# Source nodes of a graph kernel in three classes instead of four

## The chip, the cores and the metric

The kernel runs on one core of a Trainium2 chip. The metric is the device time of one execution in microseconds. Before the change it is 892.34 us, the median of three runs (891.32 to 893.25).

## What is computed

A graph has 3125 nodes of 16 features and 103,125 edges, sorted by destination, each with a source, a destination, 16 edge features and one of 90 types. Layer 0 adds up the features of each node's neighbours, puts them through two small linear layers, does this twice, takes a log-softmax, adds the input and normalises. Layer 1 is what matters here:

```python
h_src = h[src]
e = concat([h_src @ Ws.T, he @ Ws.T, h[dst] @ Ws.T]) @ Wa.T
msg = einsum('ei,eio->eo', h_src, W_rel[rel_type]) * e
h_out = segment_sum(msg, dst, num_segments=n_nodes)
x = layernorm(x + h_out)
```

So for every edge the row of its source node must be fetched, 16 features and one logit, 17 numbers (`FX`).

## The kernel before

Edges are cut into 806 tiles of 128. Two tiles (`G`) make a window, 13 windows (`CW`) a chunk, and there are 31 chunks (`WCHUNKS`). The stages: up to 38 us the edge lists are loaded, transposed and split into digits; up to some 290 us layer 0 runs on counts of neighbours; where a group of four matmuls of 200, 250, 300 and 300 columns (L1544) is closed by one of 25 (L1547); then node logits and tables are made (`node_logits`, `gather_tables`), and from about 306 us to 850 us the edge stage goes through the 31 chunks; a fold by node and the last normalisation end the kernel.

In a chunk, the source rows of the first seven windows (`QW`) are fetched by TensorE, those of the other six by GpSimd with indirect transfers (`gather_window_rows`, L632 to L641, 12 for each chunk).

TensorE's fetch is a product with one-hots. The 25 blocks of 128 nodes (`NC`) are dealt out to `KC` = 4 classes of `HC` = 7. A source number is split by 512: its remainder, 0 to 511, picks one of 4 x 128 one-hot rows; its quotient, 0 to 6, says which of the seven blocks it is. VectorE makes the one-hots, one instruction for each class and chunk (`source_one_hots`, L1361, 128 x 1792). TensorE multiplies, for each tile, 4 classes by 3 parts (the fp32 table is kept as three bf16 parts): 12 matmuls of 17 x 7 = 119 columns into one PSUM region (`gather_window`, L1698 to L1713). The result holds seven candidates for each number. VectorE multiplies them by a 0/1 selector (`mask`, L1391, two tiles at once, 238 elements), and adds the seven up (`pick_x`, L1396). The selector of a chunk is made at L1428.

The order of the work is written out by hand. TensorE's is `gather_and_sum` (L1744): in turn a gather block of this chunk (windows 3 to 6) or of the next (windows 0 to 2) and a `fill` (L1730, sums by type of the chunk before), with `sum_chunk` (L1740) once. Three PSUM banks hold gathered windows, and `GATHER_BEFORE` says whose mask frees a bank. VectorE's is `messages` (L1375): for w = 0 to 6 a mask, its sum, and between them the steps for the six windows that GpSimd fetched (scale L1400, factors L1406, weights L1413, two outer products L1419); the one-hots of the next chunk after windows `ONE_HOTS_AT`; then the same four steps for TensorE's seven windows, and the next chunk's type one-hots (L1370) and selectors. The scale step of GpSimd's windows stands between the first mask of a chunk and its sum.

SyncE loads two things for each chunk (`chunk_inputs`, L534): the remainders, spread to all partitions (L520), and 13 short rows of destination logits (L532), for which it waits until VectorE has ended the outer products of the chunk two before (L526). GpSimd waits for the first half of those outer products (L635).

In the first stage VectorE splits the source numbers: `src_digits` 0 and 1 (L984, L985), class `src_digits` 2 (L996), the remainder `rem_i` (L998); the type cast (L997) is waited for by TensorE (L1508), whose results lead to the flag (L1030) that starts layer 0.

Of the kernel before, what the change touches and what calls it, by code (L numbers as in the profile page):

```python
# [9 lines left out]
ALU = mybir.AluOpType  # L10
# [3 lines left out]
P = 128  # L14
# [25 lines left out]
NC = -(-NODES // P)  # L40
# [9 lines left out]
AHEAD = 3  # L50
FX = F + 1
QT, DT = QW * G, (CW - QW) * G
KC = 4
HC = -(-NC // KC)
NCP = KC * HC
LOW = (KC * P).bit_length() - 1
DSTS = NODES + W - 1
PAIR_SPANS = ((0, 8), (2, 12))
MCOLS = tuple(F * (b - a) for a, b in PAIR_SPANS)
# [11 lines left out]
TILES_A = GROUPS * GA  # L71
# [42 lines left out]
def build_gnn(nc, x, src, dst, attr, etype, eps1, w1a, b1a, w1b, b1b, eps2, w2a, b2a, w2b, b2b,  # L114
# [14 lines left out]
    with ctx:  # L129
        def sb(name, shape, dt=FP32):  # L130
            return ctx.enter_context(nc.sbuf_tensor(name, shape, dt))

        def sem(name):
            return ctx.enter_context(nc.semaphore(name))
# [7 lines left out]
        def carve(shape, dt=FP32):  # L142

            two = 2 if dt in (FP32, I32) else 1
            n = int(np.prod(shape[1:])) * two
            at = cursor[0]
            cursor[0] += -(-n // 16) * 16
            assert cursor[0] <= NC * DSTS_A, cursor[0]
            a = arena[0:shape[0], at:at + n]
            return a if dt == BF16 else a.bitcast(dt)  # L150
# [18 lines left out]

        lane = sb("lane", [P, KC + L])  # L170
        fold_cols = sb("fold_cols", [P, F])
# [48 lines left out]
        src_idx = carve([P, EDGE_COLS], I32)  # L220
# [15 lines left out]
        src_i, dst_i, type_i, rem_i = (ints[:, k] for k in range(4))  # L236
# [9 lines left out]
        src_digits = carve([P, 3 * TILES_A], I32).rearrange("p (k t) -> p k t", k=3)  # L246
# [31 lines left out]
        part = [carve([P, CH * 2 * F], BF16).rearrange("p (c f) -> p c f", c=CH) for _ in range(3)]  # L278
# [10 lines left out]
        cursor[0] = at_fast  # L289
        x2_parts = carve([P, KC * 3 * FX * HC], BF16).rearrange("p (k s f h) -> p k s f h", k=KC, s=3, f=FX)  # L290
        src_oh = carve([P, 2 * KC * QT * P], BF16).rearrange("p (k c e) -> p k c e", k=2, c=KC)
        pick = carve([P, QT * HC]).rearrange("p (t h) -> p t h", t=QT)
# [17 lines left out]
        PS = [ctx.enter_context(nc.psum_tensor(f"ps{k}", [P, 512], FP32)) for k in range(8)]  # L310
# [18 lines left out]
        s_rem = sem("remainders")  # L329
# [14 lines left out]
        s_int = sem("source_digit")  # L344
# [310 lines left out]
        def _(act):  # L655
# [192 lines left out]
            def sum_places(n):  # L848

                _, at = nc.values_load_multi_w_load_instructions(  # L850
                    first[0:1, bass.ds(n, 1), 0:CW].rearrange("a n w -> a (n w)"),
                    engines=(mybir.EngineType.Activation,), min_val=0, max_val=NODES - 1,
                    skip_runtime_bounds_check_because="the flag is up only for node numbers")
                return at
# [54 lines left out]
        def _(dve):  # L909
            count = [0]  # L910
            v = nc.vector
# [9 lines left out]
            def split_parts(to, of, rest, c0, c1):  # L921

                def then(ins):
# [47 lines left out]
            chain(v.tensor_reduce(worst[:, 1:2], slack, AX.XY, ALU.min))  # L971
            v.tensor_reduce(worst[:, 2:3], worst[:, 0:2], AX.X, ALU.min).then_inc(s_dmin, 1)

            dve.wait_ge(s_firstc, 1)
            pair_first = firsts.rearrange("p (g q) -> p g q", q=2)
            four = lambda t: t.rearrange("p (g q) -> p g q", q=GA)
# [11 lines left out]
                                   scalar=float(NC), in1=src_digits[:, 1, :].rearrange("p (n t) -> p n t", n=ACHUNKS),  # L988
                                   op0=ALU.mult, op1=ALU.add)
            by_tile = four(src_digits[:, 1, :])  # L990
            v.scalar_tensor_tensor(out=staged[:, 0, 2 * CA * GA + 1:], in0=tmp2[:, 1:CA], scalar=float(NC),
                                   in1=by_tile[:, 0:CA - 1, GA - 1], op0=ALU.mult, op1=ALU.add)
            v.scalar_tensor_tensor(out=staged[:, 1:, 2 * CA * GA:], in0=tmp2[:, CA:].rearrange("p (n w) -> p n w", w=CA),
                                   scalar=float(NC), in1=by_tile[:, CA - 1:GROUPS - 1, GA - 1].rearrange(
                                       "p (n w) -> p n w", w=CA), op0=ALU.mult, op1=ALU.add).then_inc(s_staged, 1)
            v.tensor_scalar(src_digits[:, 2, :], src_idx[:, 0:TILES_A], LOW, None, ALU.arith_shift_right).then_inc(s_int, 1)  # L996
            v.tensor_copy(raw3[TYPE], type_i).then_inc(s_row, 1)  # L997
            v.tensor_scalar(rem_i, src_i, KC * P - 1, None, ALU.bitwise_and).then_inc(s_rem, 1)  # L998

            dve.wait_ge(s_w, 16 * 19)  # L1000
            chain(v.tensor_scalar(eps[:, :], eps[:, :], 1.0, None, ALU.add))
# [221 lines left out]
            with dve.Else():  # L1223
# [6 lines left out]
                for k in range(4):  # L1230
                    last = v.tensor_tensor(kron[:, k, :].rearrange("p (l o) -> p l o", l=L),
                                           PS[2][:, 192 + k * F:192 + (k + 1) * F].rearrange(
                                               "p (a o) -> p a o", a=1).broadcast_to([P, L, F]),
                                           lane[:, KC:KC + L].rearrange("p (l a) -> p l a", a=1).broadcast_to([P, L, F]),
                                           ALU.mult)
# [119 lines left out]
            def source_one_hots(n, k, c):  # L1355

                if c == 0:
                    dve.wait_ge(s_bc[k], 8 * (n - k + 2))
                    if not isinstance(n, int) or n >= 2:
                        dve.wait_ge(s_g, (n - 1) * QW)  # L1360
                last = v.tensor_scalar(src_oh[:, k, c, :], spread_dig[:, k, :], lane[:, c:c + 1], None, ALU.is_equal)  # L1361
                if c == KC - 1:
                    last.then_inc(s_ohT, 1)
# [11 lines left out]
            def messages(n, k, ahead=True):  # L1375
# [58 lines left out]
                for w in range(QW):  # L1434
# [16 lines left out]
                    for c in range(KC):  # L1451
                        if ahead and ONE_HOTS_AT[c] == w:
                            source_one_hots(n + 1, 1 - k, c)
# [42 lines left out]
        def _(pe):  # L1496
            mm, tr = nc.tensor.matmul, nc.tensor.transpose
            pe.wait_ge(s_check, 16 * 3)
            row_of_first, of_next, of_wrap, of_group, of_pair = (check[:, k, :] for k in range(5))
            for g, (k, at, width) in enumerate(EDGE_T):  # L1500
# [6 lines left out]
                for q in range(width // P):  # L1507
                    last = tr(PS[g % 2][:, q * P:(q + 1) * P], raw[:, k, at + q * P:at + (q + 1) * P], ident[:, :])  # L1508
                last.then_inc(s_tr, 1)
                if g == 1:  # L1510
# [5 lines left out]
                       start=True, stop=True).then_inc(s_near, 1)  # L1516
# [5 lines left out]
            for k in range(3):  # L1522
                mm(PS[2][:, k * F:(k + 1) * F], wa_rep[:, k, :], ws_sb[:, :], start=True, stop=True)
            mm(PS[2][0:KS, 64:65], ws_rep.rearrange("o s i -> o (s i)"), wa_sb[:, 0:1],
               start=True, stop=True)
            w_all = w_lin.rearrange("i k o -> i (k o)")
            for k in range(2):
# [5 lines left out]
               start=True, stop=True).then_inc(s_t, 1)  # L1533
# [136 lines left out]
            for b in range(EDGE_BLOCKS):  # L1670
                last = tr(PS[b // 4][:, (b % 4) * P:(b % 4 + 1) * P], logit_raw[:, b * P:(b + 1) * P], ident[:, :])
# [26 lines left out]
            def gather_window(n, k, w):  # L1698

                b, before = GATHER_BANK[w], GATHER_BEFORE[w]  # L1700
                if w == 0:
                    pe.wait_ge(s_ohT, n + 1)
                if before < w:
                    pe.wait_ge(s_mask, n * QW + before + 1)
                elif not isinstance(n, int) or n >= 1:
                    pe.wait_ge(s_mask, (n - 1) * QW + before + 1)
                for q in range(G):
                    t = G * w + q
                    for i in range(KC * 3):
                        last = mm(PS[b][:, q * FX * HC:(q + 1) * FX * HC], src_oh[:, k, i // 3, t * P:(t + 1) * P],  # L1710
                                  x2_parts[:, i // 3, i % 3].rearrange("p f h -> p (f h)"),
                                  start=(i == 0), stop=(i == KC * 3 - 1))
                last.then_inc(s_g, 1)  # L1713

            def fill(n, k, i):
# [74 lines left out]

EDGE_COLS = EDGE_BLOCKS * P

ONE_HOTS_AT = (1, 4, 4, 5)
ATTR_EARLY = 1
ROWS_READY = 5
W_PARTS = (0, 1, 2, 0, 1, 0)
# [84 lines left out]
```

## Time and profile before

| what | value |
|---|---|
| runs | 892.34 us median (891.32 to 893.25) |
| the profiled execution | 889.62 us, of which the span of the trace is 887.6 us |
| TensorE matmul busy | 737.9 us, 83% |
| VectorE busy | 736.6 us, 83% |
| ScalarE busy | 440.7 us, 50% |
| GpSimd busy | 399.4 us, 45% |
| L1710, gather matmuls | 5208 of 128 x 119 |

Busy times are averages over stages with different limits, so the edge stage is read by itself: stretches of one chunk, then the instructions in order. In a timeline row the first number is the start, the second the time from the first start to the last end of the instructions merged there, then engine, line, operation, output and inputs, shape and count; what stands in brackets is the idle time of the engine before it and what ended that. "arena" is the memory that most tables share, so names there are told apart by line and shape.

### The profile page before, as it was taken

The numbers are of one execution on the slowest core, as the hardware profiler recorded it, in microseconds if no ns is written. First come the engines' busy times: TensorE is split into PE (matmuls) and PEld (weight loads), VectorE is DVE, ScalarE is ACT, GpSimd is POOL, SyncE is SP. The second block draws the span as 40 slices with busy tenths as digits, with TensorE's granted clock in tenths as the row PEclk, the third lists the DMA queues.
The fourth block names the chain that finished last, engine by engine and source line by source line (L and its number), as shares of the span: only waits on it lengthen the run. The fifth ranks groups of instructions, "written<-read, shape, count | busy, mean of one in ns | idle before, by whom it ended". The sixth has DMA issues, their size and how long they took to land.

```text
span 887.6 us, 27639 instructions
## 1 busy us (share of the span) xinstructions
PE 737.9 (83%) x9597; PEld 644.7 (73%) x9597; DVE 736.6 (83%) x1416; ACT 440.7 (50%) x1491; POOL 399.4 (45%) x380
## 2 busy tenths in 40 slices
PE   2366677677688328999999999999999999999993
PEld 2244444444433227999999999999999999999992
DVE  3899989999869819888898898899889889989941
ACT  2265666766623302355555555555555555555533
POOL 1300000000000377777767777776777777677200
PEclk9999999999989569999999999999999999999986
DMA  4000000000036120211111121121121111111100
GB/s 96 15 1 1 1 2 1 1 1 1 2 134 206 22 35 9 57 33 32 36 47 31 33 52 31 31 54 30 31 54 30 31 36 49 31 33 43 16 3 11
DMA packets 92037, 30.23 MB, mean 34 GB/s; under 512 B 77484, under 2 KB 86277, under 8 KB 91984
## 3 DMA queue, kind: packets, MB, share of 16 engines
q1 hardware_dynamic: 77800, 25.79, 11.2%
q0 software_dynamic: 11904, 3.26, 3.3%
q10 hardware_dynamic: 2280, 0.52, 0.3%
q8 instruction: 28, 0.46, 0.2%
q14 instruction: 25, 0.20, 0.1%
HBM read 28.76 MB, written 0.75 MB: 33 GB/s over the span
## 4 chain that ended last, share of the span: by engine, by line
PE 66%; DVE 21%; issue 5%; DMA 3%; ACT 2%; POOL 1%; ACTq 1%; DVEq 0%; SPq 0%; POOLq 0%
PE ps L1710 31%; PE ps L1730 23%; DVE window L1062 9%; PE ps L1740 4%; DVE window L1068 4%; PE ps L1544 4%; PE ps L1573 2%; DVE window L1098 2%; DVE window L1101 2%; POOL arena L638 1%; DMA arena<-x_tab,src_row 1%; PE ps L1775 1%; DVE window L1077 0%; DMA arena<-in_L_gnn_b2b 0%; DMA window<-in_edge_attr 0%
## 5 line engine op out<-in xcount | busy, mean ns | idle before, releaser
L638 POOL DMA_INDIRECT arena<-x_tab,src_row x372 | 389.3, 1047 | 407.5 <-DMA x_tab<-arena 270.7
L1710 PE MATMUL ps<-arena 128*128 128x119 bf16 x5208 | 322.8, 218 | 28.6 <-DVE arena L1391 20.0
L1710 PEld LDWEIGHTS ps<-arena 128*128 128x128 bf16 x5208 | 306.3, 99 | 37.4 <-DVE arena L1391 20.5
L1730 PE MATMUL ps<-arena 128*90 128x128 f32 (+1 forms) x1612 | 239.3, 291 | 0.0
L845 ACT COPY arena<-ps 90x384 f32<-90x384 f32 (+1 forms) x217 | 98.0, 451 | 223.0 <-PE ps L1730 215.9
L1730 PEld LDWEIGHTS ps<-arena 128*90 128x90 f32 x1612 | 191.6, 159 | 7.6 <-issue 7.6
L1544 PE MATMUL ps<-window 128*128 128x300 bf16 (+2 forms) x812 | 116.3, 287 | 61.0 <-DVE window L1068 60.7
L739 ACT CAST arena<-ps 128x500 f32 x203 | 121.4, 598 | 77.6 <-PE ps L1547 58.4
L1419 DVE TENSOR_TENSOR arena<-arena,ps 128x768 f32<-128x768 f32 (+1 forms) x124 | 136.6, 1122 | 1.1
L1062 DVE TENSOR_TENSOR window<-iota_hi,doubled 128x800 bf16<-128x800 f16 (+1 forms) x232 | 131.6, 627 | 0.3 <-PE ps L1547 0.3
L1544 PEld LDWEIGHTS ps<-window 128*128 128x128 bf16 x812 | 64.7, 100 | 92.0 <-DVE window L1068 71.5
L1391 DVE TENSOR_TENSOR arena<-ps,arena 128x238 f32<-128x238 f32 x217 | 87.2, 402 | 48.0 <-PE ps L1710 44.1
L862 ACT ACTIVATE arena<-ps,arena 128x1 f32 x403 | 105.0, 261 | 28.3 <-issue 3.9
L1396 DVE TENSOR_REDUCE arena<-arena 128x34 f32<-128x238 f32 x217 | 86.9, 400 | 6.4
L1361 DVE TENSOR_SCALAR arena<-arena,lane 128x1792 bf16<-128x1792 f16 x124 | 85.8, 714 | 0.0
L837 ACT CAST arena<-arena 128x2340 f32<-128x2340 bf16 x31 | 66.3, 2139 | 7.7 <-DVE arena L1370 7.7
L863 ACT COPY arena<-ps 128x11 f32 x403 | 64.3, 160 | 0.0
L1068 DVE TENSOR_TENSOR window<-iota_hi,doubled 128x2048 bf16<-128x2048 f16 (+1 forms) x58 | 62.7, 1081 | 0.0
L1740 PE MATMUL ps<-arena 90*32 90x156 f32 x992 | 40.8, 305 | 2.4 <-ACT arena L863 1.9
L1370 DVE TENSOR_TENSOR arena<-iota_hi,arena 128x2340 bf16<-128x2340 f16 x31 | 42.7, 1376 | 0.0
L1547 PE MATMUL ps<-window 128*128 128x25 bf16 x202 | 36.4, 180 | 0.0
L1740 PEld LDWEIGHTS ps<-arena 90*32 90x32 f32 x992 | 29.7, 111 | 6.8 <-ACT arena L845 2.2
(181 smaller groups left out, 396.8 us busy)
## 6 DMA issues: line engine op xcount, KB each, us to landing
arena<-rem_tab SPq DMA_DIRECT2D x31, 448.0 KB
arena<-b_tab SPq DMA_DIRECT2D x403, 6.0 KB
window<-in_edge_attr SPq DMA_DIRECT2D x12, 512.0 KB, 4.0
arena<-x_tab,src_row POOLq DMA_INDIRECT x372
arena<-in_dst SPq DMA_DIRECT2D x1, 384.0 KB
arena<-in_src SPq DMA_DIRECT2D x1, 384.0 KB
arena<-in_edge_type SPq DMA_DIRECT2D x1, 384.0 KB
arena<-const_check ACTq DMA_DIRECT2D x1, 320.0 KB, 4.1
```

Of the source, the lines that this page charges most:

```text
L638: pool.indirect_dma_start(x_rows[:, k, j, :], None, x2_tab, bass.IndirectOffsetOnAxis(ap=src_row[:, t:t + 1], axis=0),).then_inc(s_r3[k], 16)
L739: nc.scalar.copy(counts[:, :, bass.ds(at[j], WA)], PS[j % SLOTS_A][:, 0:WA * NC].rearrange("p (d c) -> p c d", c=NC)).then_inc(s_cop, 1)
L845: act.copy(by_type[:, k, :, a:b, :], PS[FILL_BANK[i]][0:RELS, 0:(b - a) * W * F].rearrange("r (w d i) -> r i w d", w=b - a, i=F)).then_inc ...
L862: nc.scalar.activation(sums[:, bass.ds(at, 1)], o[:, 0:1], ACT.Identity, bias=sums[:, bass.ds(at, 1)])
L1062: last = v.tensor_tensor(win_key[q][:, a:b, :].rearrange("p j (k w) -> p j k w", w=2), ruler(cols, b - a, d0 * NC), pairs(keys[:, a:b, q, ...
L1068: return v.tensor_tensor(win_lo[:, GA * a:GA * b, :].rearrange("p t (k w) -> p t k w", w=2), ruler(P, GA * (b - a)), pairs(doubled[:, k, G ...
L1391: v.tensor_tensor(picked[:, w % 2], g4, m4.broadcast_to([P, G, FX, HC]), ALU.mult).then_inc(s_mask, 1)
L1419: return v.tensor_tensor(outer[q][:, k, ws].rearrange("p w (d i) -> p w d i", i=F), got[:, :, q:q + 1, 0:F].broadcast_to([P, m, b - a, F]) ...
L1544: last = mm(slot[:, d0 * NC:d1 * NC], win_lo[:, GA * j + q, :], win_key[q][:, j, :], start=(q == 0), stop=(q == GA - 1 and g == 0), skip_g ...
L1710: last = mm(PS[b][:, q * FX * HC:(q + 1) * FX * HC], src_oh[:, k, i // 3, t * P:(t + 1) * P], x2_parts[:, i // 3, i % 3].rearrange("p f h ...
L1730: last = mm(PS[FILL_BANK[i]][0:RELS, at + d0 * F:at + d1 * F], type_f[:, k, G * j + q, :], outer[q][:, k, j, :], start=(q == 0), stop=(q = ...
L1740: last = mm(PS[OUT_BANK][h:h + 2 * F, 0:CW * W], w_out[:, i, :], by_type[:, k, i].rearrange("r w d -> r (w d)"), start=(i < 4), stop=(i >= ...
```

## The change

There are now three classes: block b of 128 nodes belongs to class b mod 3, with nine, eight and eight blocks (`BLOCKS`). A source number is split by 384. As that is no power of two, the quotient is made from the block number, times 43, shifted by 7; the remainder is the number less 384 times that. The remainder is made earlier in VectorE's order, in four chained instructions where there was one, and the class takes two instructions where there was one. A tile takes 3 x 3 = 9 matmuls: three of 17 x 9 = 153 columns and six of 17 x 8 = 136, the latter with a step of nine in the moving operand and in PSUM. The regions that VectorE reads grow from 17 x 7 to 17 x 9 numbers a tile. Three one-hots are made for each chunk.

```diff
-KC = 4
+KC = 3
 HC = -(-NC // KC)
 NCP = KC * HC
-LOW = (KC * P).bit_length() - 1
+BLOCKS = tuple(len(range(k, NC, KC)) for k in range(KC))
+THIRD = 43
+assert all(b * THIRD >> 7 == b // KC for b in range(NC))
...
             v.tensor_reduce(worst[:, 2:3], worst[:, 0:2], AX.X, ALU.min).then_inc(s_dmin, 1)

+            chain(v.tensor_scalar(rem_i, src_i, 7, None, ALU.arith_shift_right))
+            chain(v.tensor_scalar(rem_i, rem_i, float(THIRD), None, ALU.mult))
+            chain(v.tensor_scalar(rem_i, rem_i, 7, None, ALU.arith_shift_right))
+            v.scalar_tensor_tensor(out=rem_i, in0=rem_i, scalar=-float(KC * P), in1=src_i,
+                                   op0=ALU.mult, op1=ALU.add).then_inc(s_rem, 1)
             dve.wait_ge(s_firstc, 1)
...
-            v.tensor_scalar(src_digits[:, 2, :], src_idx[:, 0:TILES_A], LOW, None, ALU.arith_shift_right).then_inc(s_int, 1)
+            chain(v.tensor_scalar(src_digits[:, 2, :], src_digits[:, 1, :], float(THIRD), None, ALU.mult))
+            v.tensor_scalar(src_digits[:, 2, :], src_digits[:, 2, :], 7, None, ALU.arith_shift_right).then_inc(s_int, 1)
             v.tensor_copy(raw3[TYPE], type_i).then_inc(s_row, 1)
-            v.tensor_scalar(rem_i, src_i, KC * P - 1, None, ALU.bitwise_and).then_inc(s_rem, 1)
...
                 for q in range(G):
                     t = G * w + q
+                    o = PS[b][:, q * FX * HC:(q + 1) * FX * HC].rearrange("p (f h) -> p f h", h=HC)
                     for i in range(KC * 3):
-                        last = mm(PS[b][:, q * FX * HC:(q + 1) * FX * HC], src_oh[:, k, i // 3, t * P:(t + 1) * P],
-                                  x2_parts[:, i // 3, i % 3].rearrange("p f h -> p (f h)"),
-                                  start=(i == 0), stop=(i == KC * 3 - 1))
+                        c, part = divmod(i, 3)
+                        last = mm(o[:, :, 0:BLOCKS[c]], src_oh[:, k, c, t * P:(t + 1) * P],
+                                  x2_parts[:, c, part, :, 0:BLOCKS[c]],
+                                  start=(i == 0), stop=(i == KC * 3 - 1), skip_group_check=True)
                 last.then_inc(s_g, 1)
...
-ONE_HOTS_AT = (1, 4, 4, 5)
+ONE_HOTS_AT = (1, 4, 5)
```

## Rows read from the trace of the kernel before

**Rows 1.** The page: span, and the chain that ended last by line.

```profile
span 887.6 us, 27639 instructions
...
PE ps L1710 31%; PE ps L1730 23%; DVE window L1062 9%; PE ps L1740 4%; DVE window L1068 4%; PE ps L1544 4%; PE ps L1573 2%; DVE window L1098 2%; DVE window L1101 2%; POOL arena L638 1%; DMA arena<-x_tab,src_row 1%; PE ps L1775 1%; DVE window L1077 0%; DMA arena<-in_L_gnn_b2b 0%; DMA window<-in_edge_attr 0%
```

**Rows 2.** By stretch: us; PE, PEld, DVE, ACT, POOL busy; PEclk; DMA share; GB/s.

```profile
599.63:616.72 17.09, 17.09 (x256) 16.46 (x254) 15.19 (x31) 9.21 (x39) 11.64 (x13) 1.00 0.18 38
616.72:633.80 17.08, 17.08 (x256) 16.45 (x254) 15.19 (x32) 9.18 (x39) 12.76 (x13) 1.00 0.13 24
```

**Rows 3.** Timeline of TensorE in chunk 17: a gather block and the fill behind it.

```profile
626.32 1.48 PE L1710 MATMUL ps<-arena 128*128 128x119 bf16 x24
627.63 1.17 PE L1730 MATMUL ps<-arena 128*90 128x128 f32 x8
```

**Rows 4.** Timeline of TensorE early in layer 0: two starts of L1547.

```profile
50.33 0.18 PE L1547 MATMUL ps<-window 128*128 128x25 bf16 x1
...
50.80 0.18 PE L1547 MATMUL ps<-window 128*128 128x25 bf16 x1
```

**Rows 5.** Groups by line and shape, 400 to 850 us: count, busy, mean ns, idle.

```profile
L1391 DVE TENSOR_TENSOR arena<-ps,arena 128x238 f32<-128x238 f32 x185 | 74.4, 402 | 43.5 <-PE ps L1710 39.9
...
L1361 DVE TENSOR_SCALAR arena<-arena,lane 128x1792 bf16<-128x1792 f16 x103 | 71.9, 719 | 0.0
...
L1419 DVE TENSOR_TENSOR arena<-arena,ps 128x960 f32<-128x960 f32 x27 | 30.9, 1144 | 0.0
...
L1419 DVE TENSOR_TENSOR arena<-arena,ps 128x768 f32<-128x768 f32 x26 | 24.5, 944 | 0.0
```

**Rows 6.** Timeline of VectorE in chunk 17.

```profile
617.05 0.16 DVE L1400 TENSOR_TENSOR arena<-arena 128x12 f32<-128x12 f32 x1
...
623.19 0.41 DVE L1391 TENSOR_TENSOR arena<-ps,arena 128x238 f32<-128x238 f32 x1 [0.43 <-PE ps L1710]
...
623.95 1.27 DVE L1361 TENSOR_SCALAR arena<-arena,lane 128x1792 bf16<-128x1792 f16 x2
625.51 0.40 DVE L1391 TENSOR_TENSOR arena<-ps,arena 128x238 f32<-128x238 f32 x1 [0.29 <-PE ps L1710]
...
627.83 0.41 DVE L1391 TENSOR_TENSOR arena<-ps,arena 128x238 f32<-128x238 f32 x1 [0.69 <-PE ps L1710]
...
629.66 2.32 DVE L1419 TENSOR_TENSOR arena<-arena,ps 128x896 f32<-128x896 f32 x2
```

**Rows 7.** Timeline of VectorE when the edge stage starts: second masks of chunks 0 and 1.

```profile
330.42 0.39 DVE L1391 TENSOR_TENSOR arena<-ps,arena 128x238 f32<-128x238 f32 x1
...
345.51 0.40 DVE L1391 TENSOR_TENSOR arena<-ps,arena 128x238 f32<-128x238 f32 x1
```

**Rows 8.** Timelines and waits: destination logits of chunks 14, 0 and 1 (L532, L1400).

```profile
544.23 2.32 DVE L1419 TENSOR_TENSOR arena<-arena,ps 128x896 f32<-128x896 f32 x2
...
549.50 6.50 SPq L532 DMA_DIRECT2D arena<-b_tab  x13
...
566.16 0.17 DVE L1400 TENSOR_TENSOR arena<-arena 128x12 f32<-128x12 f32 x1 [0.30 <-DMA arena<-b_tab]
...
DVE arena L1400 <- DMA arena<-b_tab: 1.4, 3, 0.6
...
302.21 18.79 SPq L532 DMA_DIRECT2D arena<-b_tab  x26
```

**Rows 9.** Timeline of GpSimd: the first gather of a chunk.

```profile
605.94 0.94 POOL L638 DMA_INDIRECT arena<-x_tab,src_row  x1 [0.97 <-DVE arena L1419]
```

**Rows 10.** Timelines of VectorE and TensorE in the first stage.

```profile
20.01 1.00 DVE L977 TENSOR_TENSOR arena<-arena 128x812 f32<-128x812 f32 x1 [3.63 <-ACT arena L686]
...
26.73 0.57 DVE L996 TENSOR_SCALAR arena<-arena 128x812 int32<-128x812 int32 x1
...
28.41 2.31 DVE L998 TENSOR_SCALAR arena<-arena 128x896 int32<-128x896 int32 x1
28.54 1.75 PE L1508 MATMUL ps<-ident,arena 128*128 128x128 f32 x7 [7.61 <-DVE arena L997]
```

## The prediction

> **What bounds the kernel now.** I read the page first: the span and the chain that ended last, by line [rows 1]. The reader is to see that TensorE is named in two thirds of the chain, and that L1710, the gather by one-hot products which this change rewrites, has 31% of it alone. The second view is the table by stretch, over one chunk in the steady part of the edge stage [rows 2]: TensorE is busy for all of the 17.08 us at full granted clock (1.00, the 2.4 GHz level), while VectorE is busy for 15.19, and GpSimd for 12.76 beside the issue gaps, which are not counted. So TensorE sets the period, but VectorE has under 2 us to spare. The third view is TensorE's timeline [rows 3]: a gather block of 24 matmuls starts at 626.32 and what follows it at 627.63, so it holds TensorE for 1.31 us, 54.6 ns a matmul. There are seven blocks in a chunk, 31 chunks, and 28 periods from chunk 2 to chunk 30 that look like this one (17.09 us each).
>
> **TensorE's saving.** A block's 24 matmuls of 119 columns become 6 of 153 and 12 of 136, 2550 columns for 2856. The price of a column comes from earlier matmuls that follow each other without a gap [rows 4]: L1547's one matmul and L1544's four carry 25+200+250+300+300 = 1075 columns from one start at 50.33 to the next at 50.80, 0.44 ns a column with all overhead. A new block is then 2550 x 0.44 = 1.12 us. The bounds: if the weight loads set today's 54.6 ns, 18 of them make 0.98 us; if every column costs today's 54.6/119 = 0.459 ns, 1.17. I take 1.12, since the wider matmuls of rows 4 are nearer in width. The saving is 0.19 us a block, 1.33 a chunk, and TensorE's own period would be 17.09 - 1.33 = 15.76 us (14.8 to 16.1).
>
> That 12 of 18 matmuls now write runs of eight columns with one left free, and read their moving operand the same way, has no row: every matmul of the trace writes contiguous columns. From below a gain is excluded, because the columns are counted already. From above I take a pass at half rate, another 136 x 0.44 = 60 ns each. I take nothing, because the second tile of a block today starts at column 119, an odd place, and the block still runs at 54.6 ns throughout. The Trainium skill, "PSUM — Partial Sum Buffer", section "Specifications (TRN2)", says against this that any access to PSUM that is not contiguous slows matmuls significantly, lines there being 8 bytes. No run here shows it. By it the sum would be that of the last rival below.
>
> **VectorE's bill.** The mask (L1391) and the sum behind it (L1396) go from 238 to 306 elements, 14 instructions a chunk; the mask takes 402 ns now. Two instructions of one line differ by 192 elements and 200 ns [rows 5], 1.04 ns an element, so each grows by 71 ns: 0.99 us a chunk. The selector (L1428) grows by 28 elements, 0.03 us. One source one-hot of four goes: its mean is 719 ns [rows 5], but two in a row take 1.27 us [rows 6] as each starts before the last has ended, so I credit 0.62 us. Net: +0.40 us a chunk on VectorE. What does VectorE need by itself? In the chunk shown it idles for TensorE 0.43, 0.29 and 0.69 us [rows 6], so 17.09 - 1.41 = 15.68 without those. When the stage starts, one chunk ran without waiting: from its second mask at 330.42 to the next chunk's at 345.51, 15.09 us [rows 7]. With 0.40 added the bounds are 15.49 and 16.08; I take 15.75, towards the middle, because the start had less traffic beside it. So TensorE and VectorE come out level, and whoever is third decides.
>
> **What is late next.** Two feeders are timed to today's period.
>
> First the destination logits (L532, 13 small transfers a chunk issued by SyncE). Their buffers free when VectorE ends the outer products of the chunk two earlier. For chunk 14 that is 544.23 + 2.32 = 546.55; the first issue is at 549.50, 2.95 later; and VectorE's scale step (L1400) of chunk 14 starts at 566.16 after 0.30 us of waiting for them [rows 8], 16.66 us after the first issue. Three chunks waited for them by name, 1.4 us together, so a landing 16.3 to 16.7 us after the first issue is where waiting begins today. From below, 26 such transfers at the start took 18.79 us to issue, 0.72 each, so 13 cannot be shorter than 9.4 us. I take 16.0, just under the window, since most chunks do not wait. This closes a loop over two chunks: outer products' end, 2.95 to the issue, 16.0 to the landing, then VectorE's way from the scale step to its outer products' end. That last part is 617.05 to 631.98 = 14.93 today [rows 6], less the 1.41 of idling, plus 13 grown instructions (0.92), less the one-hot (0.62): 13.8. Together 32.75 us for two chunks, 16.4 each; as an instruction that no longer idles starts some 0.08 us sooner, I use 16.3. The same queue carries the digits for the one-hots (L520) behind the logits, one transfer a chunk as before.
>
> Second GpSimd's row gathers (L638), 12 a chunk. The first waits 0.97 us for VectorE [rows 9]; without that wait GpSimd needs at most 17.09 - 0.97 = 16.1 us and an issue gap, which is some 0.3 us, so 16.42; from below it is the 12.76 busy of rows 2. Behind a late landing VectorE's whole queue stands, since the scale step lies between the first mask and its sum; TensorE then waits at the fourth gather block for the bank.
>
> **Before and after the loop.** Four integer instructions on 896 elements now stand before VectorE's wait for the first node numbers, where it idles 3.63 us [rows 10]. By L996 (0.57 us for 812 elements) three take 0.63 each and the fourth, with two operands, about 1.0, as L977 with its two operands took for 812: 2.9 us, hidden. If each cost what L998 cost, 2.31, it would be over 5 us late; I take hidden as the nearest row of the same kind is L996, a shift by itself. The source class becomes two chained instructions, 0.57 or so more, ahead of the type cast (L997) for which TensorE waits 7.61 us: +0.7 on the path (0 to 2.3). L998 goes, but VectorE then only waits for TensorE sooner. The setup of the edge stage loses one one-hot and 17 of 476 table elements, hidden by VectorE's 20 us wait for the first rows. Chunks 0 and 1 run at VectorE's pace: +0.8. In the last chunk four blocks and an earlier start of them give back 1.0 (0 to 1.4).
>
> **Sum.** 28 x (17.09 - 16.3) = 22.1, less 0.8, less 0.7, plus 1.0: 21.6 us. The profiled execution took 889.62 us (span 887.6), so 868.0 there. It lies 2.7 below the median of the runs, 892.34, and against that I forecast **870.7 us**. A difference under about 0.2% (1.8 us) could not be told from none.
>
> **Rivals.**
> - The transfers come early enough (13 to 15 us after the first issue, as issue rates allow) and VectorE sets 15.75: 28 x 1.34 = 37.5, net 37.0, **855.3 us**. For it: no lower bound over 9.4 is in the rows. Against: three chunks were late even at 17.09. Chance 0.22.
> - GpSimd sets the pace at 16.42: net 18.3, **874.0 us**. For it: its wait today is under a microsecond. Against: it starts chunks ahead and has to use that lead up first. Chance 0.10.
> - The change buys nothing: the transfers stretch by as much as the window closes, the period stays 17.09 and only the ends move, +0.5: **892.8 us**. For it: what is waited for lands as late as the period is long. Against: bytes and counts are unchanged and the DMA engines are busy for 13 to 18% of the time [rows 2]. Chance 0.06.
> - It gets slower: the runs of eight slow the 84 stepped matmuls of a chunk. It decides from 1.33/84 = 15.8 ns each; at half rate, 60 ns, TensorE needs 15.76 + 5.04 = 20.8, and 28 x 3.7 gives, with 0.5 for the ends, **997 us**; at 30 ns about 926. For it: no matmul here has such an output. Against: the odd start that costs nothing. The skill's sentence on PSUM stands on this side. Chance 0.12.
>
> **How the numbers follow.** The forecast has 0.50. Its own range: landing after 16.66 us gives 16.7 a period and 882; the lower end joins the first rival, whose own is both engines at their faster bound, 15.7, and 854. With half a microsecond for the ends the range is 853 to 885; it leaves out the last two rivals, 0.18. Faster by over 0.2% are the forecast and the first two rivals, 0.82; within 0.2% the third, 0.06; slower the last, 0.12.
>
> **What would show it.** Right: blocks of 18 matmuls in about 1.12 us; L1391 at 473 ns; the period 16.3 with TensorE idling some 0.5 us a chunk behind L1391; L1400 waiting for the logits in most chunks, up to 1 us. No such waits and a period under 15.9 would mean the first rival; no wait of L638 on VectorE any more, the second. Wrong: a block of 1.31 us or more, or a wait that I haven't named and that lasts longer than 0.8 us a chunk.

## The result, and the profile after

The changed kernel takes **880.08 us**, the median of 15 runs (878.66 to 889.59), beside 891.95 for the kernel before on the same chip (890.01 to 893.47); the ratio is 0.987, with a 95% interval of 0.986 to 0.989. That is faster by 1.3% and inside the range, 9.4 us above the forecast of 870.7.

The profiled execution took 884.42 us, 4.3 over its median: layer 0 ran longer in it, 270.1 us from its start to the first row gather, at a mean granted clock of 0.91. The same kernel was profiled again with the last group of experiments (879.44 us, span 877.5; 264.2 us there, at 0.93). Where stages are compared in time below, that second profile is meant; single instructions last the same in both.

The page of the first profile: span, chain by engine and by line, and groups (instructions | busy us, mean ns of one | idle before).

```profile
span 882.5 us, 25008 instructions
...
PE 50%; DVE 21%; POOL 10%; issue 10%; DMA 6%; ACT 2%; ACTq 1%; DVEq 0%; SPq 0%; POOLq 0%
PE ps L1719 21%; PE ps L1739 16%; POOL arena L640 10%; DVE window L1069 8%; PE ps L1551 6%; DVE window L1075 4%; DMA arena<-x_tab,src_row 4%; PE ps L1749 3%; PE ps L1580 2%; DMA window<-in_edge_attr 2%; DVE window L1105 1%; DVE arena L1426 1%; DVE window L1108 1%; DVE arena L1398 1%; DVE arena L1368 1%
...
L1398 DVE TENSOR_TENSOR arena<-ps,arena 128x306 f32<-128x306 f32 x217 | 102.2, 471 | 17.4 <-PE ps L1719 11.9
L1403 DVE TENSOR_REDUCE arena<-arena 128x34 f32<-128x306 f32 x217 | 102.2, 471 | 6.4
```

L1719 is the gather that was L1710, L1398 the mask that was L1391, L1407 the scale step (L1400), L640 GpSimd's row gather (L638), L1005 the type cast (L997). Against [rows 1], the gather's share of the chain falls from 31% to 21%, and GpSimd's gathers rise in it from 1% to 10%.

One chunk by stretch, the columns of [rows 2]: two steady chunks (15 and 16), then a late one (13).

```profile
586.21:602.78 16.57, 16.57 (x213) 15.91 (x211) 15.48 (x31) 9.21 (x39) 12.91 (x13) 1.00 0.22 49
602.78:619.35 16.57, 16.57 (x213) 15.91 (x211) 15.48 (x30) 9.23 (x39) 10.29 (x12) 1.00 0.18 38
552.64:569.98 17.34, 17.31 (x220) 16.43 (x218) 15.60 (x30) 9.56 (x41) 13.02 (x14) 1.00 0.22 49
```

The reader is to see that TensorE is busy for all of a steady chunk still. The period fell from 17.08 to 16.57, not to 15.76, because of its gather block. TensorE's timeline, to be read against [rows 3]:

```profile
561.62 1.41 PE L1719 MATMUL ps<-arena 128*128 128x153 bf16 x18
562.87 1.16 PE L1739 MATMUL ps<-arena 128*90 128x128 f32 x8
```

A block holds TensorE for 1.25 us from its start to that of the fill behind it; before it was 1.31, and 1.12 was forecast.

Second, what VectorE and GpSimd waited for from 325 to 860 us (us in total, times, longest), in the kernel after and then, for GpSimd, in the kernel before.

```profile
DVE arena L1407 <- DMA arena<-x_tab,src_row: 30.2, 13, 16.9
DVE arena L1398 <- PE ps L1719: 10.9, 19, 1.3
...
DVE arena L1407 <- DMA arena<-b_tab: 0.9, 1, 0.9
...
POOL arena L640 <- DVE arena L1426: 3.2, 4, 1.3
```

```profile
POOL arena L638 <- DVE arena L1419: 24.8, 23, 2.3
```

VectorE waited for the logits (b_tab), on which the forecast's period rests, in one chunk. It waited for rows (x_tab) 13 times; without the one long wait at the start that is 13.3 us. GpSimd, which waited for VectorE 23 times before, hardly does so now: it runs almost without slack, at 16.79 us a chunk from chunk 3 to 30 (16.72 in the second profile). Chunk 18 shows how one becomes late: GpSimd's timeline while it fetches for it, then VectorE's.

```profile
615.05 0.95 POOL L640 DMA_INDIRECT arena<-x_tab,src_row  x1 [0.30 <-issue]
619.23 0.94 POOL L640 DMA_INDIRECT arena<-x_tab,src_row  x1 [3.23 <-issue]
```

```profile
638.43 0.17 DVE L1407 TENSOR_TENSOR arena<-arena 128x12 f32<-128x12 f32 x1 [2.03 <-DMA arena<-x_tab,src_row]
```

Gathers start 1.25 us apart as a rule; here one starts 4.18 behind the last, with nothing in the trace that it waits for. Such holds come every nine chunks (chunks 9, 18, 27), and smaller delays in nearly every chunk beside VectorE's one-hots, the type one-hots (L1377) above all. Those gathers take up to 2.09 us instead of 0.94 (that at 482.79, beside VectorE's L1377 at 482.70). Neither is new: in the kernel before GpSimd idles 3.79 us behind the same gather of chunk 9, and a gather takes up to 2.10 us, but there its waits for VectorE left room for them.

Third, the first stage, against [rows 10]: VectorE, then GpSimd and TensorE.

```profile
18.22 1.09 DVE L979 SCALAR_TENSOR_TENSOR arena<-arena 128x896 int32<-128x896 int32 x1
20.08 1.00 DVE L984 TENSOR_TENSOR arena<-arena 128x812 f32<-128x812 f32 x1 [0.76 <-ACT arena L688]
...
27.40 1.11 DVE L1004 TENSOR_SCALAR arena<-arena 128x812 int32<-128x812 int32 x1
28.43 2.30 DVE L1005 CAST arena<-arena 128x896 f32<-128x896 int32 x1
...
28.16 2.09 POOL L605 TENSOR_TENSOR src_row<-src_row,arena 128x812 int32<-128x812 int32 x1
...
30.79 1.75 PE L1515 MATMUL ps<-ident,arena 128*128 128x128 f32 x7 [9.79 <-DVE arena L1005]
```

The four early operations end in VectorE's idle time, 0.76 us of which is left. But the cast takes 2.30 us, and TensorE starts at 30.79, 2.25 later than before.

The spans of the profile before (887.6) and of the second one after (877.5), part by part, beside the forecast:

| part | before | after | difference | forecast |
|---|---|---|---|---|
| to the start of layer 0 | 38.25 | 40.99 | +2.7 | +0.7 |
| from there to the first row gather | 262.66 | 264.22 | +1.6 | 0 |
| to chunk 2's first mask | 58.83 | 57.45 | -1.4 | +0.8 |
| 28 periods | 479.00 (17.11 each) | 466.76 (16.67) | -12.2 | -22.1 |
| the rest | 48.90 | 48.04 | -0.9 | -1.0 |
| sum | | | -10.2 | -21.6 |

### The profile page after: what moved, and what is told of

It is laid out like the page before. It is cut to its first block, busy times and chain, and to the rows that moved or that the text cites. A ratio compares the mean times of both kernels' runs of the same rounds, so it can differ in the third digit from the quotient of the medians.

```text
span 882.5 us, 25008 instructions
## 1 busy us (share of the span) xinstructions
PE 734.0 (83%) x8295; PEld 632.8 (72%) x8295; DVE 748.2 (85%) x1389; ACT 441.7 (50%) x1491; POOL 401.3 (45%) x380
## 4 chain that ended last, share of the span: by engine, by line
PE 50%; DVE 21%; POOL 10%; issue 10%; DMA 6%; ACT 2%; ACTq 1%; DVEq 0%; SPq 0%; POOLq 0%
PE ps L1719 21%; PE ps L1739 16%; POOL arena L640 10%; DVE window L1069 8%; PE ps L1551 6%; DVE window L1075 4%; DMA arena<-x_tab,src_row 4%; PE ps L1749 3%; PE ps L1580 2%; DMA window<-in_edge_attr 2%; DVE window L1105 1%; DVE arena L1426 1%; DVE window L1108 1%; DVE arena L1398 1%; DVE arena L1368 1%
## 5 line engine op out<-in xcount | busy, mean ns | idle before, releaser
L640 POOL DMA_INDIRECT arena<-x_tab,src_row x372 | 391.2, 1052 | 406.8 <-DMA x_tab<-arena 280.6
L1719 PE MATMUL ps<-arena 128*128 128x136 bf16 (+1 forms) x3906 | 311.6, 236 | 26.6 <-DVE arena L1398 16.9
L1719 PEld LDWEIGHTS ps<-arena 128*128 128x128 bf16 x3906 | 287.3, 100 | 38.6 <-DVE arena L1398 20.0
L1551 PE MATMUL ps<-window 128*128 128x300 bf16 (+2 forms) x812 | 123.3, 299 | 58.6 <-DVE window L1075 58.6
L1551 PEld LDWEIGHTS ps<-window 128*128 128x128 bf16 x812 | 67.5, 104 | 92.2 <-DVE window L1075 68.2
L1398 DVE TENSOR_TENSOR arena<-ps,arena 128x306 f32<-128x306 f32 x217 | 102.2, 471 | 17.4 <-PE ps L1719 11.9
L1403 DVE TENSOR_REDUCE arena<-arena 128x34 f32<-128x306 f32 x217 | 102.2, 471 | 6.4
L1368 DVE TENSOR_SCALAR arena<-arena,lane 128x1792 bf16<-128x1792 f16 x93 | 65.7, 709 | 0.0
L1377 DVE TENSOR_TENSOR arena<-iota_hi,arena 128x2340 bf16<-128x2340 f16 x31 | 42.7, 1377 | 0.0
L1407 DVE TENSOR_TENSOR arena<-arena 128x12 f32<-128x12 f32 (+1 forms) x62 | 10.8, 175 | 32.3 <-DMA arena<-x_tab,src_row 30.2
```

The lines of the kernel that those rows point to most:

```text
L640: pool.indirect_dma_start(x_rows[:, k, j, :], None, x2_tab, bass.IndirectOffsetOnAxis(ap=src_row[:, t:t + 1], axis=0),).then_inc(s_r3[k], 16)
L1398: v.tensor_tensor(picked[:, w % 2], g4, m4.broadcast_to([P, G, FX, HC]), ALU.mult).then_inc(s_mask, 1)
L1403: step(("x", w), v.tensor_reduce(x_src[:, w], picked[:, w % 2], AX.X, ALU.add))
L1551: last = mm(slot[:, d0 * NC:d1 * NC], win_lo[:, GA * j + q, :], win_key[q][:, j, :], start=(q == 0), stop=(q == GA - 1 and g == 0), skip_g ...
L1719: last = mm(o[:, :, 0:BLOCKS[c]], src_oh[:, k, c, t * P:(t + 1) * P], x2_parts[:, c, part, :, 0:BLOCKS[c]], start=(i == 0), stop=(i == KC ...
```

## The experiments

The theory: (1) TensorE still sets the steady chunk, because a matmul of 136 columns in runs of eight costs as much as one of 153; (2) GpSimd's gathers, now without slack, make the late chunks; (3) the start lost its time where the cast ran beside GpSimd. The rivals: something other than the step holds a matmul at 69 ns; the logits make the late chunks.

### Where the step costs

Three kernels vary the access alone; in the first both sides are in one piece.

```diff
-                        last = mm(o[:, :, 0:BLOCKS[c]], src_oh[:, k, c, t * P:(t + 1) * P],
-                                  x2_parts[:, c, part, :, 0:BLOCKS[c]],
+                        last = mm(PS[b][:, q * FX * HC:q * FX * HC + FX * BLOCKS[c]], src_oh[:, k, c, t * P:(t + 1) * P],
+                                  x2_parts[:, c, part].rearrange("p f h -> p (f h)")[:, 0:FX * BLOCKS[c]],
```

> In the two classes of eight blocks the gather's matmuls read their first 136 table columns in one piece and write 136 PSUM columns in one piece, so that their products are added to other columns than the reference wants; counts and sizes stay those of the changed kernel. Theory (runs of eight columns with a step cost about 10 ns a matmul over 136 x 0.44 = 60): a block of 18 falls from 1.25 us to 1.12 to 1.16, TensorE's own period from 16.575 to 15.7 to 15.95; the time falls by less than that, since GpSimd's row gathers need 16.4 to 16.8 us a chunk: 871 to 879 us, with TensorE idling. Rival (something else holds a matmul at 69 ns, the weight loads or the width of the widest class): the block stays at 1.25 us, the shortest periods at 16.57, and the time at 880.

> As the flat version, but the PSUM side alone keeps its step: 136 table columns are read in one piece and written as seventeen runs of eight with one column between them (the products belong to other columns than the reference wants). If the output's step is what costs, a block takes 1.25 us as in the changed kernel; if the table's step in SBUF costs, 1.12 to 1.16; if each has a share, something between.

> The opposite: the table is read in runs of eight with a step, and PSUM is written in one piece of 136 columns (the products belong to other columns than the reference wants). If the output's step is what costs, a block takes 1.12 to 1.16 us; if the table's step costs, 1.25. This and the run before it must not both be at the low end if stepping is the cause.

TensorE's timelines at a block and the fill behind it: both sides in one piece; the step in PSUM alone; the step in SBUF alone.

```profile
561.30 1.30 PE L1719 MATMUL ps<-arena 128*128 128x153 bf16 x18
562.43 0.67 PE L1739 MATMUL ps<-arena 128*90 128x128 f32 x4
```

```profile
561.62 1.42 PE L1719 MATMUL ps<-arena 128*128 128x153 bf16 x18
562.87 1.16 PE L1739 MATMUL ps<-arena 128*90 128x128 f32 x8
```

```profile
560.38 1.39 PE L1719 MATMUL ps<-arena 128*128 128x153 bf16 x18
561.61 0.67 PE L1739 MATMUL ps<-arena 128*90 128x128 f32 x4
```

1.13, 1.25 and 1.23 us. Without a step the block is within 0.01 of the forecast's price; so the twelve stepped matmuls cost (1.25 - 1.13) / 12 = 10 ns each. A step on either side costs nearly all of it (10 ns in PSUM, 8 in SBUF) and both together no more than one. The rival falls: loads and the widest class are the same in all three. The times were 873.92 us (two runs; ratio 0.980, 0.974 to 0.986), 879.87 and 876.35 (one run each). With both sides in one piece the shortest periods fell to 15.83, but the mean of the 28 only to 16.44, since seven chunks took 17.2 to 18.9: of the 0.74 that a steady chunk gained, the mean kept 0.23.

### Who is late

```diff
-                for j in range(DT):
+                for j in range(DT - 1):
...
-                        dve.wait_ge(s_r3[k], 8 * DT * (n - k + 2))
+                        dve.wait_ge(s_r3[k], 8 * (DT - 1) * (n - k + 2))
```

> GpSimd fetches the rows of eleven of a chunk's twelve tiles; those of the twelfth are left out and stand as zeros. TensorE's and VectorE's work stays that of the changed kernel. Theory (GpSimd's gathers are what comes late): GpSimd needs about 1.25 us less a chunk, 15.5 for 16.8; the scale step no longer waits for rows behind the start of the stage (about 13 us of such waits go), nearly all periods are 16.575, and the time falls by 28 x (16.705 - 16.575) = 3.6 us, to 876 to 877. Rival (the destination logits are what comes late): the waits of the scale step and the uneven periods stay, the time stays at 880.

878.73 us (two runs; 0.985, 0.979 to 0.991). Waits from 325 to 860 us:

```profile
DVE arena L1408 <- DMA arena<-x_tab,src_row: 16.4, 1, 16.4
DVE arena L1399 <- PE ps L1720: 14.4, 23, 1.3
...
DVE arena L1408 <- DMA arena<-b_tab: 5.6, 9, 0.9
...
POOL arena L640 <- DVE arena L1427: 38.8, 24, 2.6
```

Lines stand one lower here. After the start no wait for rows is left, GpSimd waits for VectorE again, and every period from chunk 7 to chunk 30 lies between 16.45 and 16.70; the mean is 16.557 for 16.670. The theory of the late chunks is shown: it was the gathers. The logits are waited for in nine chunks, never for more than 0.9 us, and the periods don't show it. The time fell by less than the 3.6 expected: the periods gave 28 x 0.113 = 3.2, but the stretch behind the last of them took 49.8 us for 48.0. GpSimd is not in that, as its last gather starts at 817.63, before the stretch begins at 827.02. The fold by node is: its 40 matmuls hold TensorE from 840.80 to 846.90, 6.1 us for 5.2, and the granted clock of the 14 us from 848 on is 0.74 for 0.87 in the same part of the changed kernel. The difference between the two times, 878.73 and 880.08, is not clear of noise; the periods and the waits carry the conclusion.

### One piece without leaving anything out

The table's columns are ordered with the row block outside, so that the first eight blocks are one piece in SBUF and in PSUM; the mask then reads PSUM with a step.

```diff
-        x2_parts = carve([P, KC * 3 * FX * HC], BF16).rearrange("p (k s f h) -> p k s f h", k=KC, s=3, f=FX)
+        x2_parts = carve([P, KC * 3 * FX * HC], BF16).rearrange("p (k s h f) -> p k s h f", k=KC, s=3, f=FX)
...
-                tables = lambda s: x2_parts[:, :, s].rearrange("p k f h -> p k h f")
+                tables = lambda s: x2_parts[:, :, s]
...
-                    g4 = PS[GATHER_BANK[w]][:, 0:G * FX * HC].rearrange("p (t f h) -> p t f h", t=G, f=FX)
+                    g4 = PS[GATHER_BANK[w]][:, 0:G * FX * HC].rearrange("p (t h f) -> p t f h", t=G, f=FX)
...
-                        last = mm(o[:, :, 0:BLOCKS[c]], src_oh[:, k, c, t * P:(t + 1) * P],
-                                  x2_parts[:, c, part, :, 0:BLOCKS[c]],
+                        last = mm(PS[b][:, q * FX * HC:q * FX * HC + FX * BLOCKS[c]], src_oh[:, k, c, t * P:(t + 1) * P],
+                                  x2_parts[:, c, part, 0:BLOCKS[c]].rearrange("p h f -> p (h f)"),
```

> The table's columns stand in another order, row block outside and feature inside, so that the first eight row blocks of a class are 136 columns in one piece in SBUF and in PSUM; VectorE's mask reads PSUM with a step of 17 instead. Nothing is left out. Theory (a step on either side costs some 10 ns a matmul; GpSimd's gathers come next): a block takes 1.13 us as in the flat version, the shortest periods are 15.8, but the mean over the chunks stays at 16.4, since GpSimd keeps its 16.5 us a chunk: 872 to 876 us. If the mask pays for its step, L1398 takes more than 0.47 us and VectorE sets the period; at 0.1 us more on each of 14 masks and sums that would be 17 us and 882. Rival (TensorE alone is the bound and GpSimd only follows): 28 x 0.8 = 22 us less than the changed kernel, 858.

> The one-piece columns alone, in five rounds: 6 to 8 us under the changed kernel of this call, as 28 x (16.70 - 16.44) = 7.3 us of the periods says.

873.96 us (four runs; 0.981, 0.978 to 0.984) and 872.33 (six; 0.977, 0.974 to 0.980), the latter beside 879.00 for the changed kernel on the same chip. The mask, and the stretches of chunks 16, 17 and 18:

```profile
L1398 DVE TENSOR_TENSOR arena<-ps,arena 128x306 f32<-128x306 f32 x217 | 102.1, 471 | 7.2 <-PE ps L1718 2.8
```

```profile
592.94:608.77 15.83, 15.83 (x213) 15.11 (x211) 15.31 (x31) 9.21 (x39) 10.39 (x11) 1.00 0.18 36
608.77:624.60 15.83, 15.83 (x213) 15.11 (x211) 15.31 (x30) 9.19 (x39) 11.79 (x12) 1.00 0.12 19
624.60:643.46 18.86, 16.89 (x217) 15.33 (x214) 15.39 (x31) 9.32 (x40) 14.24 (x15) 1.00 0.23 56
```

The mask takes 471 ns with the step as without. TensorE's own period is 15.83, but a late chunk now costs 3 us, with TensorE idle for 2 of them, and the mean is 16.43. GpSimd takes 16.50 us a chunk from chunk 3 to 30, some 0.3 of it waits for VectorE. Of the scale step's waits behind the start, rows end 11.6 us in seven chunks and logits 5.5 in six, so both feeders hold this kernel, GpSimd the more:

```profile
DVE arena L1407 <- DMA arena<-x_tab,src_row: 32.5, 8, 20.9
...
DVE arena L1407 <- DMA arena<-b_tab: 5.5, 6, 1.8
```

### Both relieved

The two edits above together show who comes next.

> The one-piece columns, and GpSimd fetches the rows of eleven tiles of twelve; those of the twelfth are left out and stand as zeros. With TensorE and GpSimd both relieved this shows who is next. If VectorE: periods of 15.8 us, even, with TensorE idle by some 0.1 us a chunk, and 28 x 0.85 = 24 us less than the changed kernel, 856 to 860 us. If the destination logits' loop over two chunks: periods of 16.3, the scale step waiting for the logits in most chunks, 868 to 870. If GpSimd still: 15.5 to 16 with uneven chunks and waits for rows, some 862.

863.48 us (two runs; 0.969, 0.966 to 0.971). A plain chunk (4) and a late one (5) by stretch, and the waits:

```profile
391.76:407.58 15.82, 15.69 (x210) 14.82 (x209) 15.34 (x31) 9.01 (x37) 11.41 (x12) 1.00 0.16 24
407.58:424.94 17.36, 16.69 (x217) 15.40 (x214) 15.38 (x30) 9.43 (x40) 11.15 (x12) 1.00 0.23 58
```

```profile
DVE arena L1408 <- DMA arena<-x_tab,src_row: 18.8, 1, 18.8
...
DVE arena L1408 <- DMA arena<-b_tab: 9.5, 10, 1.8
```

Now it is the logits: ten waits of up to 1.8 us, none for rows after the start. The mean period is 16.20, between the even 15.8 and the 16.3 expected of the loop alone, but not in the loop's shape: sixteen of the 28 periods lie at 15.8, where TensorE is busy for nearly all of the time, and five at 17.3 to 17.5. So the logits come next behind TensorE and GpSimd; that it is the loop over two chunks which makes them late is not shown.

### The start

```diff
             v.scalar_tensor_tensor(out=rem_i, in0=rem_i, scalar=-float(KC * P), in1=src_i,
                                    op0=ALU.mult, op1=ALU.add).then_inc(s_rem, 1)
+            v.tensor_copy(raw3[TYPE], type_i).then_inc(s_row, 1)
...
-            v.tensor_copy(raw3[TYPE], type_i).then_inc(s_row, 1)
```

> The changed kernel with one step moved: the type cast stands right behind the four remainder operations, ahead of the wait for the first node numbers. Nothing is left out. Theory (the start is 2.5 us later because the cast now runs after the class operations and beside GpSimd): the cast takes about 1.3 us instead of 2.30, TensorE's transposes start before 22 us instead of at 30.79, the wait for node numbers ends 0.5 us later, and layer 0 starts 4 us sooner, at 36.5 to 37: 875.5 to 877 us. Rival (what TensorE waits for there is something else, or layer 0 waits for another engine anyway): layer 0 still starts at 40 or later and the time stays at 880.

880.97 us (four runs; 0.987, 0.985 to 0.990): no gain. On top of the one-piece columns the same edit seemed to give 7 us (866.63 below, 873.96 above), so the four combinations were run beside each other on another chip.

> Both of the two edits before at once; nothing is left out. They lie in different stages, so the gains should add: 4 to 8 us of the one and 3 to 4.5 of the other under 880, that is 868 to 872 us. If the edge stage is bound by GpSimd from the moment that its table is there, an earlier start is kept in full; if the end depends on something else, the sum falls short of that.

866.63 us (five runs; 0.973, 0.971 to 0.976).

> The changed kernel itself, as the corner of a square of four on one chip, in five rounds: 879 to 881 us. The square tells whether the early cast is worth anything: it moved the start of layer 0 forward by 2.45 us, yet its time was not under the changed kernel's, while together with the one-piece columns it seemed to give 7.

> The early cast alone, in five rounds beside the changed kernel. If the earlier start is kept (and the first timing was disturbed by layer 0's clock and by one long hold of GpSimd in the second chunk): 2 to 3 us under the changed kernel of this call. If it is given back in layer 0 or at the start of the edge stage whatever the run: within 1 us of it.

> Both edits, in five rounds. If the earlier start is kept: 2 to 3 us under the one-piece columns alone and 8 to 11 under the changed kernel. If it is given back: within 1 us of the one-piece columns alone.

| us, ratio to before | columns stepped | columns in one piece |
|---|---|---|
| cast late | 879.00 (0.984, 0.982 to 0.987) | 872.33 (0.977, 0.974 to 0.980) |
| cast early | 878.36 (0.984, 0.982 to 0.987) | 870.53 (0.976, 0.973 to 0.979) |

The columns give 6.7 and 7.8 us, as the periods say. The early cast gives 0.6 and 1.8, not told apart from none. Against that stand the 7.3 us on the first chip, where the runs of the two kernels don't overlap (871.71 to 877.28 and 866.23 to 870.99). So with stepped columns no gain is seen on either chip, and what the early cast is worth beside one-piece columns stays open. In the timelines of the early cast alone the first lines are as expected:

```profile
19.02 0.62 DVE L981 CAST arena<-arena 128x896 f32<-128x896 int32 x1
...
37.81 0.25 DVE L1084 TENSOR_TENSOR window<-iota_hi,doubled 128x182 bf16<-128x182 f16 x1 [1.71 <-ACT doubled L727]
```

Layer 0 starts 3.2 us sooner than at 40.99. The place itself can be read as well: with the cast gone, a step on two numbers a lane stands beside GpSimd's last operation of this stage and takes 1.85 us, where it took 0.15 in the kernel before. With the early cast, then before:

```profile
28.34 1.85 DVE L1008 TENSOR_SCALAR eps<-eps 128x2 f32<-128x2 f32 x1
...
30.64 0.15 DVE L1001 TENSOR_SCALAR eps<-eps 128x2 f32<-128x2 f32 x1
```

TensorE's clock needs care here. From 28 to 40 us the profiles show a granted clock of 0.50, the 1.2 GHz level, in all four profiles with the early cast, and 1.00 for the changed kernel. But that 1.00 stands there for want of an entry, as the first one in its trace is at 47.64 us. The matmuls tell the pace: the seven transposes and the start of layer 0 in the changed kernel; the same transposes with flat columns, where 0.50 is on record at that time; and both with the early cast, whose record has 1.00 from 21.40 to 24.81 us and 0.50 from there to 45.29.

```profile
31.00 1.75 PE L1515 MATMUL ps<-ident,arena 128*128 128x128 f32 x7 [9.79 <-DVE arena L1005]
44.89 1.94 PE L1551 MATMUL ps<-window 128*128 128x200 bf16 x8 [7.21 <-DVE window L1075]
```

```profile
31.04 1.76 PE L1515 MATMUL ps<-ident,arena 128*128 128x128 f32 x7 [9.81 <-DVE arena L1005]
```

```profile
21.12 1.08 PE L1515 MATMUL ps<-ident,arena 128*128 128x128 f32 x7 [0.22 <-ACT arena L685]
41.72 1.94 PE L1551 MATMUL ps<-window 128*128 128x200 bf16 x8 [7.21 <-DVE window L1075]
```

So the changed kernel runs its transposes at the lower level, and layer 0 begins at that level with either cast, with the same 1.94 us. The early cast closes the gap before the last seven transposes; in this profile the clock rises among them, and it falls again 0.7 us after TensorE's work there ends at 24.09. From layer 0's start to the first row gather the four profiles of this chip show 264.2 and 264.6 us with the late cast, 264.7 and 265.8 with the early one. So 0.5 to 1.2 of the 3 us go back there. The spans of the profiled executions are 2.0 and 3.7 us shorter with the early cast; why the medians gain less these runs don't settle, as profiles of one kernel differ by more.

Both edits, at 870.53 and 866.63 us, are the fastest version that leaves nothing out: 0.976 and 0.973 of the time before, for the 0.984 to 0.987 of the changed kernel.

## Why the prediction was right or wrong

**TensorE's block: the mis-sized term.** "I take nothing", it says of the runs of eight, because a tile that starts at column 119 costs nothing today. An odd start is not a step. The price is 10 ns on 60, so the block is 1.25 us for 1.12; the other term, 0.44 ns a column, held (1.13 in one piece). 12 x 10 ns x 7 blocks are 0.84 us a chunk, more than half of the 1.33 credited. The rival of slower by stepped matmuls had the mechanism right and decided from 15.8 ns; it measured 10, below that. The Trainium skill, "PSUM — Partial Sum Buffer", section "Specifications (TRN2)", has the sign right with "significantly", which is a sixth here. Its counterpart, "SBUF — State Buffer", section "Specifications (TRN2)", says that each access that crosses into a new line of 16 bytes pays; the run with the step in SBUF alone agrees in sign, with 8 ns.

**VectorE: right.** 473 ns were forecast for the mask, 471 measured. Its busy time of a steady chunk rose by 0.29 us, from 15.19 to 15.48, for 0.40 forecast, and VectorE never set the period of 16.57.

**Who is late next: the wrong feeder first.** The forecast took the logits' loop at 16.3 and had GpSimd at "at most" 16.42 as a rival of 0.10. The sign named for that rival came, no wait of L638 on VectorE any more (3.2 us in 4 for 24.8 in 23). GpSimd's pace in the changed kernel, 16.7 to 16.8, is above that bound, because the bound was read from one chunk and the holds come every ninth; the trace of the kernel before has them too. The floor of 16.57 explains 28 x (16.57 - 16.3) = 7.6 us of the miss, and the late rows 28 x (16.67 - 16.57) = 2.8. With the step alone taken away the mean fell to 16.44, so 28 x (16.44 - 16.3) = 3.9 would have stayed with GpSimd and the logits. The loop's 16.3 came near the mean with both others relieved, 16.20, but as that is made of periods of 15.8 and 17.4, the nearness is partly luck. Two readings beside it were wrong: that 13 transfers cannot take less than 9.4 us to issue, when [rows 8] has 13 in 6.50, and the upper end of the range, 885, which the sum behind it, 882 and half a microsecond, doesn't reach.

**The start: +2.7 for +0.7.** The four early operations were hidden, as priced (0.62, 0.63, 0.63 and 1.09). What failed is "the source class becomes two chained instructions, 0.57 or so more": the second took 1.11, and the cast 2.30 for 1.27. [Rows 10] had the reason in them: L998 took 2.31 us from 28.41 on. That was taken as the price of an operation that goes, and was the price of the place, beside GpSimd's work at 28.1 to 30.3; the cast moved into that place. Put elsewhere it took 0.62, and what came into its place, two numbers a lane, took 1.85. The Trainium skill, "GPSIMD Engine Reference", section "Key points", says that the two engines share their SBUF interfaces and contend under some VectorE instructions; these rows agree.

**The ends.** Chunks 0 and 1 were not 0.8 slower but 1.4 faster, the last chunk 0.9 better as forecast, though the first profile of the same kernel has 2.7 there. The 1.6 us before the first gather belong to no part of the change; profiles of the changed kernel differ there by up to 6 us.

So the direction was right for the reason given, less TensorE work where TensorE is the bound. That the time lies inside the range is partly luck: its upper part stood for later logits, and the step, which brought the time there, was priced outside the range. A kernel whose narrow classes lie in one piece measures 872.33 where 870.7 was forecast, but for another reason in the main, GpSimd's rows more than the logits.

## What to carry to other kernels

A class that is narrower than its region gains only if its columns stay in one piece on both sides of the matmul; here the step took back what the narrower class had saved, and an order of the table that removes it cost VectorE nothing. When the bound is lowered, take each feeder's own pace over many rounds, with its rare holds, and not from one; the one without slack decides. A long row beside another engine's work may be the price of its place, and whatever is moved there inherits it.

## What the runs showed that was not expected

A step in SBUF costs nearly as much as one in PSUM, and the two don't add: 8, 10 and 10 ns on a matmul of 136 columns. A stepped matmul of 136 takes the 69 to 70 ns of a full one of 153; whether it is the covered width or the runs that count was not tried.

GpSimd idles for 2.9 to 4.7 us behind the 113th, 221st and 329th gather with twelve a chunk, and for 2.7 to 4.5 behind the 113th, 223rd and 333rd with eleven, with nothing in the trace that it waits for. In the kernel before it is 3.79, 1.43 and 1.75 us behind the same three. The cause stays open.

A granted clock of 1.00 in a profile can stand for a stretch without an entry: up to 47.64 us the changed kernel's matmuls keep the pace of the 1.2 GHz level under it (seven transposes in 1.75 us, for 1.08 where 1.00 is on record). The time of a matmul whose size is known tells the two apart.
